# Moving the half swaps and the last normalisations of a transformer block kernel

**Trace summary.** How to read it: one execution, slowest core, us unless ns; L and a number is a source line. 1 busy time by engine, 2 the same in 40 slices (tenths; PEclk the granted TensorE clock), 3 DMA queues, 4 the chain that set the end, 5 groups by cost and what they waited for, 6 DMA issues and landing times.

```text
span 1477.4 us, 24070 instructions
## 1 busy us (share of the span) xinstructions
PE 1406.6 (95%) x8164; PEld 1216.4 (82%) x8164; DVE 1007.6 (68%) x2207; ACT 904.3 (61%) x1826; POOL 927.3 (63%) x818
## 2 busy tenths in 40 slices
PE   6999999699999999999999999999999988999998
PEld 4778888578888888888888888888888877878886
DVE  6776776767666766666666666766676687775665
ACT  4544444577767766777777767776776664544433
POOL 3656354477776777777767776777677752754443
PEclk9999999899999999999999999999999999999999
DMA  4000001000000000000000000000000030000000
GB/s 168 1 1 1 1 1 51 22 8 2 22 1 8 22 2 8 22 2 8 21 3 8 1 22 8 1 23 1 8 9 1 1 111 1 0 15 1 15 15 15
DMA packets 11415, 23.29 MB, mean 16 GB/s; under 512 B 928, under 2 KB 5024, under 8 KB 11168
## 3 DMA queue, kind: packets, MB, share of 16 engines
q1 hardware_dynamic: 11296, 21.78, 4.4%
HBM read 19.68 MB, written 2.10 MB: 15 GB/s over the span
## 4 chain that ended last, share of the span: by engine, by line
PE 67%; DVE 11%; ACT 11%; issue 7%; POOL 3%; DMA 0%; DVEq 0%; ACTq 0%; POOLq 0%
PE ps L1545 20%; PE ps L1547 19%; PE ps L1546 19%; PE ps L1942 6%; DVE before_l L346 2%; ACT swapped L915 2%; ACT swapped L916 2%; ACT own_h L939 2%; ACT before_h L939 2%; ACT probs L965 1%; DVE own_l L346 1%; DVE ps L1427 1%; POOL um_l L346 1%; POOL hid_l L346 1%; DVE v_l L346 1%
## 5 line engine op out<-in xcount | busy, mean ns | idle before, releaser
L707 POOL TENSOR_SCALAR probs<-probs,inv_sum 128x128 f32<-128x128 f32 (+7 forms) x256 | 197.7, 775 | 211.2 <-DVE inv_sum L1412 211.1
L965 ACT ACTIVATE probs<-ps,neg_max 128x128 f32<-128x128 f32 (+7 forms) x256 | 189.6, 741 | 149.3 <-DVE neg_max L1427 149.2
L1427 DVE CUSTOM_DVE_ANT_0 ps<-ps,causal 128x128 f32<-128x128 f32 (+7 forms) x256 | 194.9, 761 | 123.7 <-PE ps L1547 123.4
L346 POOL TENSOR_TENSOR hid_l<-hid,hid_h 128x512 fp32r<-128x512 f32 x80 | 109.4, 1369 | 188.6 <-ACT hid_h L810 188.6
L691 POOL TENSOR_TENSOR rot_sin<-swapped,rope 128x512 f32<-128x512 f32 x128 | 165.0, 1289 | 57.0 <-ACT swapped L916 56.8
L1942 PE MATMUL ps<-ident,probs 128*128 128x128 f32 x1152 | 170.7, 275 | 21.0 <-DVE before_l L346 17.0
L697 POOL TENSOR_TENSOR rot<-rot,rot_sin 128x512 f32<-128x512 f32 x124 | 159.9, 1290 | 17.8
L1942 PEld LDWEIGHTS ps<-ident,probs 128*128 128x128 f32 x1152 | 131.5, 141 | 43.2 <-issue 22.2
L1545 PE MATMUL ps<-k_h,q_h 128*128 128x384 f32 (+5 forms) x384 | 151.4, 394 | 3.6 <-issue 3.6
L346 DVE TENSOR_TENSOR own_l<-ps,own_h 128x128 fp32r<-128x128 f32 (+3 forms) x256 | 123.9, 484 | 40.7 <-ACT own_h L939 40.7
L346 DVE TENSOR_TENSOR before_l<-ps,before_h 128x512 fp32r<-128x512 f32 x128 | 88.0, 687 | 80.9 <-ACT before_h L939 80.6
(11 more groups left out here) (202 smaller groups left out, 4407.5 us busy)
## 6 DMA issues: line engine op xcount, KB each, us to landing
w_raw<-attn_w SPq DMA_DIRECT2D x32, 256.0 KB, 2.8
w_in<-ffn_w SPq DMA_DIRECT2D x12, 576.0 KB, 9.0
x_sb<-x_in SPq DMA_DIRECT2D x4, 512.0 KB, 5.6
out<-x_sb SPq DMA_DIRECT2D x3, 512.0 KB, 3.2
rope<-rope_w SPq DMA_DIRECT2D x1, 1024.0 KB, 7.0
w_in<-ffn_w SPq DMA_DIRECT2D x2, 264.0 KB, 4.1
expand_raw<-expand_w SPq DMA_DIRECT2D x2, 256.0 KB, 5.1
out<-x_sb SPq DMA_DIRECT2D x2, 256.0 KB, 2.1
```

What stands on the lines that cost most here:

```text
L346: return eng.tensor_tensor(dst, src, high.bitcast(F32), ALU.subtract)
L707: pool.tensor_scalar(probs[s % 4][:, 0:n], probs[s % 4][:, 0:n], inv_sum[:, s % 4:s % 4 + 1], 1.0, ALU.mult, ALU.mult).then_inc(probs_read ...
L965: act.activation(probs[t % 4][:, 0:a * n].rearrange("p (a n) -> p a n", a=a), view, ACT.Exp, bias=neg_max[:, t % 4:t % 4 + 1], scale=-1.0, ...
L1427: dve.tensor_tensor_reduce(out=view, in0=view, in1=causal[:, SEQ - a * n:].rearrange("p (a n) -> p a n", a=a), scale=-SCALE, scalar=HUGE, ...
```

**Old kernel.**

| | before |
|---|---|
| median of three runs | 1478.05 us |
| profiled execution, its own time | 1479.14 us |
| span of its trace | 1477.4 us |
| TensorE busy | 1406.6 us (95%), 8164 matmuls |
| VectorE busy | 1007.6 us (68%) |
| ScalarE busy | 904.3 us (61%) |
| GpSimd busy | 927.3 us (63%) |
| mean granted TensorE clock | 0.993 |

**Computes.**

```python
x = x + 0.5 * ffn(layernorm(x))
x = x + attn(layernorm(x))
x = x + 0.5 * ffn(layernorm(x))

# attn
q, k, v = einsum("bsd,dnh->bsnh", x, wq | wk | wv)
q, k = llama_rope(q), llama_rope(k); q = q / sqrt(128)
logits = where(causal, einsum("bqnh,bknh->bnqk", q, k), -1e30)
attn = einsum("bnqk,bknh->bqnh", softmax(logits), v)
return einsum("bqnh,nhd->bqd", attn, wo)

# ffn, over the two chosen experts e of each token with weight c
h_e = silu(x @ w_up.T + 2 * (x @ up_A[e].T @ up_B[e].T)) * (x @ w_gate.T + 2 * (x @ gate_A[e].T @ gate_B[e].T))
out = sum(c * h_e) @ w_down.T + sum(2 * (c * h_e @ down_A[e].T @ down_B[e].T))
```

**Modification.** The cosine product of step 0 stands before the low halves of that step, and its swap at the end of step 0, where it stood in step 1 behind the copies. The swap of step 6's projection stands in step 7 behind the copies, where it stood at the end of step 6. At the turn from the first feed-forward stage to the attention, the cosine products, swaps, rotations and values of the first unit are put in another order, the first projection's swap no longer waits for its cosine product (the cosine product waits for the swap), and the last chunk's statistics, normalisation and transposes, which stood ahead of the attention and in its step 1, stand in its steps 3 to 9, with a buffer of their own. At the turn to the second feed-forward stage the masks' low half, the low-rank products, the copies and the normalisation of the last chunk are put in another order, and TensorE transposes that chunk behind the first step's up product. The statistics of the last chunk there move into the attention's steps 39 and 40. The diff, cut to its core:

```diff
@@ -74,15 +74,18 @@
-FIRST_MASK_BANK, FIRST_SPREAD_BANKS = [OUT0, OUT0], [[OUT1, OUT0, OUT1, OUT0], [D2, OUT0, D2, OUT0]]
-LN_BANKS = [[(U, G), (D1, D2), (D1, D2), (S0, S1)], [(G, S1), (OUT1, G), (OUT1, D1), (S0, S1)]]
+FIRST_MASK_BANK, FIRST_SPREAD_BANKS = [OUT0, OUT0], [[OUT1, OUT0, OUT1, OUT0], [D2, D2, OUT0, D2]]
+LN_BANKS = [[(U, G), (D1, D2), (D1, D2), (S0, S1)], [(G, S1), (OUT1, G), (OUT1, D1), (D1, D2)]]
 LOGIT_BANKS = [[OUT0, OUT1, D1, OUT0], [U, G, OUT1, OUT0]]
...
 FIRST_PROJECTIONS = [U, S1, S0, D1]
-FIRST_VALUES = [D1, D2, S1]
-LAST_ROWS_BANKS = (OUT0, G)
+FIRST_SIDE_BANK = G
+FIRST_VALUES = [D2, S1, OUT0]
+LAST_ROWS_BANKS = (OUT0, S1)
+LAST_STATS_AT, LAST_NORM_AT, LAST_TURN_AT = [3, 4], 5, (6, 8)
...
@@ -98,6 +101,8 @@
 LATE_ROTATION_AT = 2
+LATE_SWAP_AT = 7
...
@@ -868,10 +892,9 @@
                     act.activation(table_scratch[:], minus_half[:, 0:1], ACT.Exp)
+                    swap_halves(1, FIRST_PROJECTIONS[1])
+                    dm_high_part(g)
                     rope_high(0, 0, 0)
-                    swap_halves(1, FIRST_PROJECTIONS[1])
-                if not ahead and f == 0:
-                    dm_high_part(g)
                 if not ahead and f == 1:
...
@@ -910,7 +933,11 @@
             def swap_halves(index, bank):
-                act.wait_ge(proj_cos, index + 1)
+                if index == 0:
+                    act.wait_ge(proj_done, 1)
+                else:
+                    act.wait_ge(proj_cos, index + 1)
                 need(act, proj_sin, index)
...
@@ -939,8 +966,13 @@
                                        ACT.Copy).then_inc(pT_high, 1)
-                    before = side_work(p, t - 1, first, last) if t % SEQ_TILES == 1 else None
-                    if before and before[0] == "proj":
+                    if first and t == 1:
+                        rope_high(2, 0, 2)
+                    if first and t == 2:
+                        rope_high(3, 0, 3)
+                    before = side_work(p, t - 1, first, last) if t > 0 else None
+                    if before and before[0] == "proj" and t % SEQ_TILES == LATE_SWAP_AT:
                         swap_halves(before[2], misc_bank(t - 1))
...
@@ -965,17 +994,22 @@
                                        accum_out=row_sum[:, t % 4:t % 4 + 1]).then_inc(exp_done, 1)
-                    if turn and t % SEQ_TILES == LATE_ROTATION_AT:
-                        rope_high(turn[2], turn[1], turn[3])
                     if first and t == 0:
+                        value_high(0, 0, 0, FIRST_VALUES[0])
+                        swap_halves(3, FIRST_PROJECTIONS[3])
+                    if first and t == 1:
                         value_high(1, 0, 1, FIRST_VALUES[1])
                         value_high(2, 0, 2, FIRST_VALUES[2])
-                    if first and t == 1:
-                        rope_high(3, 0, 3)
+                        swap_halves(before[2], side_bank(0, first))
+                    if turn and t % SEQ_TILES == LATE_ROTATION_AT and not (first and t == 2):
+                        rope_high(turn[2], turn[1], turn[3])
+                    if side and side[0] == "proj" and (t + 1) % SEQ_TILES != LATE_SWAP_AT and not (first and t == 0):
+                        swap_halves(side[2], misc_bank(t))
                     if first and t == 2:
-                        layer_norm_high(2 * CHUNKS - 1, CHUNKS - 1, LAST_ROWS_BANKS)
-                    if side and side[0] == "proj" and t % SEQ_TILES != 0:
-                        swap_halves(side[2], misc_bank(t))
+                        rope_high(turn[2], turn[1], turn[3])
+                    for kt, at in enumerate(LAST_TURN_AT):
+                        if first and t == at + 1:
+                            layer_norm_high(2 * CHUNKS - 1, CHUNKS - 1, LAST_ROWS_BANKS, [kt])
                     for kind, at in PAIR_SPLITS_AT.items():
...
@@ -1002,10 +1036,9 @@
             rope_high(1, 0, 1)
-            swap_halves(2, FIRST_PROJECTIONS[2])
             act.wait_ge(out_done, 2 * CHUNKS)
             split_pair("v", 0)
-            swap_halves(3, FIRST_PROJECTIONS[3])
+            swap_halves(2, FIRST_PROJECTIONS[2])
             attention(0, True, False)
...
@@ -1233,24 +1266,25 @@
                 g = CHUNKS * f
+                if f == 1:
+                    aggregate(2 * CHUNKS + 3, 1)
                 mask_low_part(g, FIRST_MASK_BANK[f])
+                mask_low_rank(g, UM_UP)
                 if f == 1:
-                    last = 2 * CHUNKS + 3
-                    stats_pair(2 * CHUNKS - 2)
-                    layer_norm_low(last - 1, 2, LN_BANKS[f][2])
-                mask_low_rank(g, UM_UP)
+                    layer_norm_low(2 * CHUNKS + 2, 2, LN_BANKS[f][2])
+                    um_first_low(g, UM_UP)
+                    mask_low_rank(g, UM_UP_STEP)
+                    mask_low_rank(g, UM_GATE)
+                    layer_norm(2 * CHUNKS + 3, 3, 1, xn_of(3, f), 1)
+                    um_first_low(g, UM_GATE)
+                    mask_low_rank(g, UM_GATE_STEP)
+                    return
                 mask_low_rank(g, UM_UP_STEP)
...
                 mask_low_rank(g, UM_GATE)
-                if f == 0:
-                    mask_low_rank(g, UM_GATE_STEP)
-                    um_first_low(g, UM_GATE)
-                else:
-                    stats_pair(2 * CHUNKS - 1)
-                    um_first_low(g, UM_GATE)
-                    mask_low_rank(g, UM_GATE_STEP)
-                    aggregate(last, 1)
+                mask_low_rank(g, UM_GATE_STEP)
+                um_first_low(g, UM_GATE)
...
@@ -1323,21 +1357,16 @@
                 if not ahead and f == 0:
-                    if f == 0:
-                        rope_sum(0, 0)
-                        rope_cos(1, 1, FIRST_PROJECTIONS[1])
+                    rope_cos(1, 1, FIRST_PROJECTIONS[1])
                     for j in range(2):
...
                     dm_sum(g)
-                    if f == 0:
-                        rope_low_part(dve, 0, 0, 0)
+                    rope_sum(0, 0)
                     dm_low_part(g)
-                    if f == 0:
-                        rope_cos(2, 2, FIRST_PROJECTIONS[2])
-                        rope_sum(1, 1)
-                        rope_low_part(dve, 1, 0, 1)
-                        rope_cos(3, 3, FIRST_PROJECTIONS[3])
-                    update_x(g, c)
+                    rope_low_part(dve, 0, 0, 0)
+                    rope_sum(1, 1)
+                    rope_cos(2, 2, FIRST_PROJECTIONS[2])
+                    rope_low_part(dve, 1, 0, 1)
...
@@ -1473,6 +1503,23 @@
+            def last_rows(t):
+                n, c = 2 * CHUNKS - 1, CHUNKS - 1
+                for half, at in enumerate(LAST_STATS_AT):
+                    if t == at:
+                        dve.wait_ge(x_updated, 2 * CHUNKS - 1 + half)
+                        dve.nop(nofuse=True)
+                        for tt in (2 * half, 2 * half + 1):
+                            tile_stats(c, tt, 0, tt == CT - 1)
+                        if half == 1:
+                            aggregate(n, 0)
+                if t == LAST_NORM_AT:
+                    layer_norm(n, c, dst=xn_last)
+                for kt, at in enumerate(LAST_TURN_AT):
+                    if t == at + 1:
+                        layer_norm_low(n, c, LAST_ROWS_BANKS, [kt])
             def attention(p, first, last):
...
@@ -1492,30 +1539,38 @@
                         take_maximum(p, t)
-                    if first and t < 2:
-                        if t == 1:
-                            rope_sum(3, 3)
-                            value_low(0, 0, 0, FIRST_VALUES[0])
-                        rope_low_part(dve, 2 + t, 0, 2 + t)
+                    if first and t == 1:
+                        rope_sum(2, 2)
+                        rope_low_part(dve, 2, 0, 2)
+                        first_side = side_work(p, 0, first, last)
+                        rope_cos(first_side[2], first_side[3], side_bank(0, first))
+                        value_low(0, 0, 0, FIRST_VALUES[0])
+                    if first and t == 2:
+                        rope_sum(3, 3)
+                        invert_sum(p, t, first)
+                        value_low(1, 0, 1, FIRST_VALUES[1])
+                        rope_low_part(dve, 3, 0, 3)
+                    side = side_work(p, t, first, last)
+                    if side and t % SEQ_TILES == 0 and not (first and t == 0):
+                        rope_cos(side[2], side[3], misc_bank(t))
                     for group in groups[ahead:]:
                         turned_low(*group)
-                    side = side_work(p, t, first, last)
-                    if first and 2 <= t < 4:
-                        value_low(t - 1, 0, t - 1, FIRST_VALUES[t - 1])
-                    if side and side[0] == "proj":
+                    if first and t == 3:
+                        value_low(2, 0, 2, FIRST_VALUES[2])
+                    if side and side[0] == "proj" and t % SEQ_TILES != 0:
```

(99 more changed lines are left out.)

**Estimate beforehand.** TensorE was taken to bound the kernel, waiting mainly behind copied halves. Gains of 12 us in steady attention, 5 at the first turn and 2 at the second summed to 19 us, 1459 us; predicted 1460 us, range 1450 to 1471.

**After the run.** The kernel now needs 2.7% less time.

The changed kernel takes 1439.07 us (median of 4 runs, 1437.91 to 1439.68) where the kernel before took 1478.16 us beside it: ratio 0.9732, 95% interval 0.9716 to 0.9749, so 39 us less. The profiled execution's span is 1437.9 us against 1477.4.

The account below looks back on a forecast made before the run.

Parts of the forecast that it names:

- which wait goes, and why: Steps 6 and 7 of each unit: with the swap behind the copies, before_l ends about 1.2 us earlier, ending TensorE's 0.41 us wait.
- 12 us of the 25 for steady attention: Attention stretch: of TensorE's idle waits of 14.4, 7.4 and 3.3 us, the moved swaps and cosine product return 12 us.
- too small a part of it: step 0: Step 0: cosine product (0.68 us) fills VectorE's idle 0.53 us, swap fills ScalarE's idle 0.45 us; next copies some 0.7 us later.
- the first turn, 5 us: Turn into the attention: taking the last chunk's work off full VectorE returns 4 us of idle time and 1 us of clock.
- the second turn, 2 us: Turn after the attention: normalising the last chunk behind the first products returns perhaps 1 to 3 us of a 3.65 us wait.
- The way to a slower kernel: Step 0's swap ahead of the copies delays before_h 0.5 us in 32 units, giving about 1483 us; slower had chance 0.05.

**Why the prediction was right in direction and too small.**

I forecast 1460 us: 12 us less in the steady attention, 5 us at the first turn and 2 us at the second. It was 1439.07 us, outside my range of 1450 to 1471. A unit below is one head of one batch, eight steps long, and a pair is four units; the kernel has 32 units.

The main cause of the gain is ScalarE's order in steps 6 and 7. Two activations that swap the halves of a projection stood ahead of the copies of a transposed tile, for whose low half (before_l) TensorE's next transposes waited; behind the copies, they cost TensorE nothing. Moved alone in the kernel before, this swap took the kernel from 1478.7 to 1454.9 us; put back alone in the changed kernel, it raised 1439.1 to 1464.9 us. Second comes the swap of step 0 with its cosine product, 10 to 11 us. With both put back the changed kernel took 1450.2 us, with the cosine product alone put back 1441.8 us, so the swap carries 8.4 of the 11.1 us; the cosine product's move without it brought nothing (1451.8 us). The turns come third with 3.8 us. Put in one after another, the turns brought 3.8 us, step 0 then 10.0 and step 6 then 25.8; such a row adds up to the whole by construction, and that the parts are nearly independent is shown by step 6 alone, 23.8 us in the kernel before against 25.8 us as the last one. The 2 us between them fit a stall of some 3 us that step 6's old place makes once step 0's swap has moved (below).

**Right: which wait goes, and why.** I had named the chain exponential, two swaps, before_h, before_l, transposes, and said that the wait behind it should go while the later swap does no harm. In the changed kernel's timeline the copy comes 1.34 us sooner after the exponential, and the wait is gone. The swap ends 0.66 us later behind the exponential (2.98 us after its start against 2.32), and GpSimd works through its rotation without making TensorE wait in a steady unit.

**Wrong: "So I count 12 us of the 25 for steady attention."** This is the step that missed. The attention's 30 units between the second and the last gave 32.7 us. Three errors lie in the term, and the path of step 0's swap further down is a fourth.

The first is that I took half of the recorded idle time off for a harm that did not come. I feared that step 0's swap, put ahead of the next copies, would delay them by 0.7 us and make new waits. The copy before_h does come later. In the first unit of a pair it starts 1.73 us after the exponential of step 0, where it was 0.91 us before, and 0.38 us after TensorE's step 1 begins with its first score product (means over the pairs). But before_l then ends 1.70 us after the step begins, and the transposes that need it start at 1.87 us. In the other three units before_h starts no more than 0.1 us after the step begins. TensorE after, at those transposes:

```profile
704.03 0.28 PE L1598 MATMUL ps<-wo_h,oB_l 128*128 128x256 f32 x1
704.15 1.04 PE L2005 MATMUL ps<-ident,probs 128*128 128x128 f32 x8
```

The transposes follow 0.12 us behind the last product, the pitch of the products themselves. The slack was thin, and step 6's move pays for it. With step 6's swap alone put back, before_l ended at 2.08 us and the same transposes started at 2.22 us, 0.35 us late, which is some 3 us over eight pairs; with the cosine product put back behind the low halves before_l ended at 2.23 us and they started at 2.37 us. Where they wait they start 0.14 us behind the end of before_l, so by an estimate from these figures the slack in the changed kernel was 1.87 - 0.14 - 1.70 = 0.03 us. So the harm that I feared is real where the other move is missing, but it is a third of a microsecond in one unit of four.

The second error is that the 25 us were not all steady: 3.3 us for scaled probabilities and 0.3 us for before_l stood before 310 us, at the first turn, and 21.5 us behind it.

The third error is that recorded idle time is not all of a stall, so that even the full 25 us was too little. TensorE before, at the transposes of step 7:

```profile
715.58 0.28 PE L1547 MATMUL ps<-wv_h,xnT_l 128*128 128x256 f32 x1
716.26 0.84 PE L1942 MATMUL ps<-ident,probs 128*128 128x128 f32 x6 [0.41 <-DVE before_l L346]
716.86 0.30 PE L1545 MATMUL ps<-k_h,q_h 128*128 128x128 f32 x1
```

And after:

```profile
697.21 0.28 PE L1598 MATMUL ps<-wv_h,xnT_l 128*128 128x256 f32 x1
697.33 0.82 PE L2005 MATMUL ps<-ident,probs 128*128 128x128 f32 x6
697.90 0.31 PE L1596 MATMUL ps<-k_h,q_h 128*128 128x128 f32 x1
```

A value product is recorded as 0.28 us long, but the next starts 0.12 us after its start. The profile counts the idle time from the end of the bar, 0.41 us; from start to start the transposes came 0.68 us behind the last product before and 0.12 us after, so the stall was 0.56 us, and all of it came back. Shorter stalls leave no idle time at all. In one step 2 before, at 726.22 us, a product with before_h started 0.33 us behind a product of a kind whose pitch is 0.23 us, with no wait shown.

The busy times of the 30 units show the same in sum. Before, then after (PE, PEld, DVE, ACT, POOL):

```profile
307.80:1191.80 884.00, 859.80 (x5371) 762.86 (x5370) 590.21 (x1419) 630.65 (x1350) 638.38 (x602) 1.00 0.03 9
```

```profile
303.70:1155.00 851.30, 848.15 (x5382) 766.28 (x5380) 593.17 (x1420) 631.55 (x1352) 643.05 (x602) 1.00 0.03 9
```

TensorE's idle time fell from 24.2 to 3.2 us, 21.0 us of the gain; the other 11.7 us came out of its "busy" time, for the same products at the same granted clock of 1.00. So 24.2 us of idle time stood for about 36 us of stalls, an estimate from the 32.7 us gained and the 3.2 us of idle time that are left. The Trainium skill, "Perfetto Trace Analysis", section "Identifying the Most-Contended Engine", says that matmul busy time is a poor measure of how near a kernel is to its limit because the instructions are pipelined, and advises the share of the peak arithmetic and the busy share of the weight load instead. The rows agree as to the load: the load's time is nearly the same in both, 762.9 and 766.3 us, and its share rose from 86% to 90% of the stretch, while the matmuls' busy time changed for equal work.

**Right, and too small a part of it: step 0.** I said that the cosine product moves into VectorE's idle time and the swap into ScalarE's. Both did. I credited this with little, because I saw only the wait at the transposes of step 7 as the path. The swap's old place in step 1 was on a path of its own, to the products of step 2 that take before_h and before_l: with the swap alone put back there the kernel took 1451.8 us and step 2 went from 3.49 to 3.91 us. The cosine product alone put back cost under 3 us.

The path runs through VectorE. In step 1 the swap stood ahead of ScalarE's copy of the values, v_h; VectorE waited for v_h, with before_l two instructions behind. VectorE, then TensorE, in the second unit of a pair, before:

```profile
753.91 0.69 DVE L346 TENSOR_TENSOR v_l<-ps,v_h 128x512 fp32r<-128x512 f32 x1 [1.16 <-ACT v_h L929]
...
755.11 0.68 DVE L346 TENSOR_TENSOR before_l<-ps,before_h 128x512 fp32r<-128x512 f32 x1
...
755.94 0.48 PE L1545 MATMUL ps<-before_h,v_h 128*128 128x512 f32 x1 [0.52 <-DVE before_l L346]
```

And after:

```profile
733.19 0.69 DVE L356 TENSOR_TENSOR v_l<-ps,v_h 128x512 fp32r<-128x512 f32 x1 [0.56 <-ACT v_h L956]
...
734.40 0.68 DVE L356 TENSOR_TENSOR before_l<-ps,before_h 128x512 fp32r<-128x512 f32 x1
...
735.22 0.48 PE L1596 MATMUL ps<-before_h,v_h 128*128 128x512 f32 x1
```

With the swap alone put back the wait for v_h was 1.17 us and TensorE's 0.52 us again.

**Too large: the first turn, 5 us.** I had called VectorE the full engine there, 9.12 of 10 us, while TensorE works only 3.53. These are two stretches: the 9.12 us stand from 270 to 280 us, where TensorE was busy for 8.81 us; where TensorE was busy for 3.53 us, from 280 to 290, VectorE was busy for 6.66 us and GpSimd, the fullest, for 8.34. In the kernel with only the turns changed, the third unit's first exponential started 336.12 - 334.23 = 1.9 us sooner, and the clock was not won back: over the two stretches from 280 to 300 us it stood at 0.91 and 0.75 before, at 0.83 in both there, and at 0.85 and 0.66 in the changed kernel. The first exponential starts 6 to 7 us sooner, at 270.0 and 268.7 against 276.1 us; but the idle time moved on to the steps behind, into a wait on GpSimd. TensorE, then GpSimd, of the changed kernel:

```profile
279.72 0.69 PE L2005 MATMUL ps<-ident,probs 128*128 128x128 f32 x2 [3.90 <-POOL probs L720]
```

```profile
276.26 1.27 POOL L704 TENSOR_TENSOR rot_sin<-swapped,rope 128x512 f32<-128x512 f32 x1 [2.37 <-DVE rot L1429]
277.67 1.53 POOL L710 TENSOR_TENSOR rot<-rot,rot_sin 128x512 f32<-128x512 f32 x1
279.18 1.04 POOL L720 TENSOR_SCALAR probs<-probs,inv_sum 128x256 f32<-128x256 f32 x2
```

The scaling of the second tile's row stands behind a rotation's sine product and sum, and these waited for VectorE's sum of the projection before. No run moved that scaling, so what the turn would be worth without it stays open.

**Close: the second turn, 2 us.** From the last unit's exponential to the end the kernel took 285.6 us before and 282.9 after, 2.7 us less, and the granted clock no longer fell there. TensorE's wait of 3.65 us for the normalised last chunk is gone there, and one of 0.9 us for the same kind of tile is left. In the kernel with the turns alone the same stretch was 3.4 us shorter than before.

**The way to a slower kernel** was that step 0's swap delays before_h in every unit by 0.5 us. It did not: step 1 went from 2.68 to 2.66 us and step 2 got 0.41 us shorter. Step 1 grew only where one of the other moves was missing: by 0.09 us on average with step 6's swap put back, and by 0.15 us with the cosine product put back.

**What to carry to other kernels.**

On an engine that works in program order, look for work that nobody waits for soon, standing ahead of work that the bottleneck waits for; here two 0.6 us activations moved behind two copies gave 24 us, as the place comes up once in each of 32 units. Size such a stall by the starts of the bottleneck's instructions around it, against their pitch where nothing stalls, and not by the recorded idle time. Do not halve a gain for a possible later delay without looking at the slack of what would be delayed, as the change's other half leaves it; and expect less at a turn that happens once, where the next wait in the row is ready to take over.

**What I had not expected of the hardware.**

In the steady attention TensorE's matmul bars now leave no gap (113.4 us busy in 113.4 us, the pair from 417.1 us on), and before they were 115.1 us of 118.0 for the same products: stalls of under some 0.16 us between 256-wide products (0.28 us bars at a 0.12 us pitch) do not show as idle time (0.28 - 0.12 = 0.16). And step 0, for which no idle time was recorded before, still lost 0.11 us when step 6's swap moved.
